# A fused attention and mixture-of-experts block: weights masked on two engines, first scores on two bank pairs, maxima written straight into the stacks

## Chip, cores and metric

One core of one Trainium2 chip. The metric is the device time of an execution in microseconds (us), lower is better; the median of three runs of the kernel before is 736.93 us (734.34 to 737.03).

## What is computed

The input x is 4 batches of 512 tokens with 256 features, f32. Two residual branches, each `x = x + layernorm(f(layernorm(x)))`:

- f is causal attention with 16 heads of 16 features: `qkv = x @ Wqkv`, rotary embedding of q and k, `softmax(mask(q k^T / 4)) v`, then `@ Wo`.
- f is a mixture of 32 experts of width 96, 8 per token: `scores = softmax(x @ wg.T)`, the best eight normalised to sum 1, and per expert `(silu(x @ w1) * (x @ v1)) @ w2`, weighted and added.

Products are made of f32 numbers split into a high part that TensorE reads at full rate and a low rest (names ending in h and l).

## The kernel before

**Work units.** The 2048 tokens are 16 tiles of 128 (four per batch). A tile is *projected*: statistics and normalised copy xn (VectorE with a power on GpSimd, lines 627 to 652), transposition, products with Wqkv into the bank pair AC (826), rotary embedding (663, 665, and 410 on GpSimd), transposition of q and k (854), a split into high and low (503, 671), and six DMAs of 128 KB that *spill* both to DRAM (two on ScalarE's queue, line 511; four on SyncE's, 300 and 305). Then a *group* of four heads of one batch is loaded back as two *stacks*, qs and ks, in which the three terms of the split product lie under one another on the partitions (318). There are 16 groups and four places for stacks.

A group is worked in five *waves* of up to 1024 columns (WAVES, line 40 on); a wave has one or two blocks that cross the causal diagonal. For wave n, `scores` (883) puts q k^T with a causal mask added by a matmul (864) into a bank pair, and VectorE takes the row maxima (681, 685). The 16 maxima per row of a group are split (693, 695), transposed (890), copied (527), and go by a DMA to DRAM (325) and by two more (332) into two extra rows of qs. With them `weigh` (909) computes the transposed scores minus their maximum, the mask again added by a matmul for each bank (864), ScalarE takes the exponential (517) and `weigh_values` (923) multiplies by v. Scores run LEAD = 9 waves ahead of weights. Before expert work starts, scores use the bank pair GU; from wave 44 they share SW with the weights.

When a batch's groups are through, its four tiles are *closed*: Wo, layernorm, residual, second layernorm, router logits, top 8 and gates. Then 24 *steps* of expert work per batch, 96 in all: a gate product and an up product of six matmuls of 512 columns each (984), tanh (572), the gate multiplications on VectorE (756, 760, 765), the split of the hidden values (579 on ScalarE, 446 on GpSimd), and twelve matmuls of 256 columns down into AC (1016), two steps later. Weights of each round of three steps are loaded (345, 347), copied high by ScalarE (563, 565) and subtracted by GpSimd (437, 440). At the end of a batch the sums are copied, normalised, added to x and stored (587, 770 to 781, 450, 456, 363).

**What sets the order.** The program is written as numbered slots H; in each slot every engine issues a fixed list of pieces, and semaphores order them across engines. Two slots are a wave (weights of wave n = H/2 in even slots, scores of wave n + 9 in odd ones) and, from slot 72, also an expert step. Tables at the top (lines 53 to 70) give the slots of the projections, closings, loads and finishes. The first seven tiles are projected every four slots from slot -46, the other nine every six from -10, two of them between the first nine scores (slots -17 to -1). Each engine and each DMA queue runs in the order of issue, so a waiting piece holds up what stands behind it: SyncE's loads of weights and stacks, its spills and its stores of maxima are one queue, and GpSimd's list is weights low, hidden low, finish, project, close.

Of the kernel before, what the change touches and what calls it, by code (L numbers as in the profile page):

```python
# [4 lines left out]
F32 = mybir.dt.float32  # L5
# [6 lines left out]
P = 128  # L12
# [43 lines left out]
TURN_QK = [7 if t < 7 and t != 3 else 5 for t in range(TILES)]  # L56
CLOSE_AT = [46 + 4 * i for i in range(4)] + [start + 5 * i for start in (88, 126, 168) for i in range(4)]
# [10 lines left out]
FINISH_AT = [STEP_AT[PER * b + PER + 1] + 1 for b in range(BATCHES)]  # L68
END = FINISH_AT[-1] + 8
# [14 lines left out]
def build(nc, x, wqkv, wo, wgT, w13, w2, ident, mask, rope, out):  # L84
    ctx = ExitStack()
    with ctx:
# [10 lines left out]
        max_dram = nc.dram_tensor("max_dram", (2, 2, 2, 2, SEQ), F32).ap()  # L97
# [33 lines left out]
        maxhl = sb("maxhl", [P, 2, 16])  # L131
# [40 lines left out]
        fin_rstd = sb("fin_rstd", [P, QT])  # L172

# [8 lines left out]
        def score_banks(n):  # L182
            return GU if n < EARLY else SW
# [23 lines left out]
        s_spill_q = [sem(f"s_spill_q{r}") for r in range(2)]  # L207
        s_spill_k = [sem(f"s_spill_k{r}") for r in range(2)]
        s_load = [sem(f"s_load{k}") for k in range(SLOTS_STACK)]
        v_ready = sem("v_ready")  # L210
# [4 lines left out]
        s_max_out = sem("s_max_out"); s_max_in = sem("s_max_in")  # L215
        weigh_psum = sem("weigh_psum")
        exp_done = sem("exp_done")
        pv_psum = sem("pv_psum")
# [32 lines left out]
        fin_scale = sem("fin_scale"); fin_norm = sem("fin_norm"); fin_ready = sem("fin_ready")  # L251
# [21 lines left out]
        def _(sp):  # L273
# [21 lines left out]
            def spill_rest(t):  # L295
# [3 lines left out]
                for m in (0, 1):  # L299
                    sp.dma_start(qk_dram[b, 1, :, m, cols].rearrange("(w p) t -> p w t", p=P),  # L300
                                 f32(qkTh[:, t % 2, 2:4])).then_inc(s_spill_k[t % 2], 16)
# [6 lines left out]
            def load_stacks(G):  # L308
                b, g, k = G // PERB, G % PERB, G % SLOTS_STACK
                for r in range(2):  # L310
                    for landed in (s_spill_q, s_spill_k, s_spill_low):
                        sp.wait_ge(landed[r], 32 * QT // 2 * (b + 1))
                wait(sp, weigh_psum, NWAVE * (G - SLOTS_STACK + 1))
                alone(sp)
                for which, stack in enumerate((qs, ks)):
# [50 lines left out]
            for H in SLOTS:  # L366
                n = H // 2
                if H % 2 and n % NWAVE == 2 and 0 <= (n + 3) // NWAVE < GROUPS:
                    store_maxima((n + 3) // NWAVE)
# [717 lines left out]
```

## Time and profile before

| | before |
|---|---|
| median of runs | 736.93 us |
| profiled execution | 734.38 us, of which the span from first to last instruction is 732.6 us |
| TensorE busy | 682.9 us (93%), mean granted clock 0.972 of full speed |
| VectorE busy | 488.3 us (67%) |
| GpSimd busy | 433.2 us (59%) |
| ScalarE busy | 316.7 us (43%) |
| chain that ended last | TensorE 72%, VectorE 9%, GpSimd 7%, issue 5%, DMA 3% |

PE is TensorE, PEld its weight loads, DVE VectorE, ACT ScalarE, POOL GpSimd, SP SyncE; SPq and ACTq are their DMA queues. Busy time of PE is modelled, so a busy PE is not PE at its peak; the granted clock says at which of two speeds (1.2 or 2.4 GHz) it ran. The chain is followed back from the last instruction to what released it.

### The profile page before, as it was taken

To read this page: it belongs to the slowest core of one execution; us is meant where nothing else is said; L and a number is where in the kernel's file an instruction comes from. 1 tells how busy PE (TensorE), PEld (TensorE's weight loads), DVE (VectorE), ACT (ScalarE), POOL (GpSimd) and SP (SyncE) were. 2 spreads that over 40 slices of the span, in tenths; PEclk is the share of its full clock that TensorE was granted. 3 is DMA by queue.
4 is the path that set the end of the run, shared out by engine and by line. 5 is a ranking of instruction groups with operands and counts; after the bars stand their busy time and mean duration, and the time that the engine had idled before them with its cause. 6 is when DMAs were issued, how large, how long until landed. Compare 5 with 4: busy or idle time off the path is not lost.

```text
span 732.6 us, 11871 instructions
## 1 busy us (share of the span) xinstructions
PE 682.9 (93%) x4148; PEld 495.4 (68%) x4148; DVE 488.3 (67%) x837; ACT 316.7 (43%) x530; POOL 433.2 (59%) x332
## 2 busy tenths in 40 slices
PE   6869979898899999999999999999799999999994
PEld 2534535455467776777677777778688788888884
DVE  4767747666568675648686565767755777867775
ACT  2303434634445354455444455544344444444441
POOL 2312111334155475855476776667999788898864
PEclk9979999978899999999999999999999999999998
DMA  3895645622463434353542324344434555455530
GB/s 119 221 255 162 161 122 132 160 84 46 91 187 100 128 101 125 111 142 100 137 140 73 111 88 132 111 130 122 137 112 140 147 165 157 140 178 158 165 81 29
DMA packets 78399, 95.26 MB, mean 130 GB/s; under 512 B 8868, under 2 KB 51364, under 8 KB 78340
## 3 DMA queue, kind: packets, MB, share of 16 engines
q1 hardware_dynamic: 69312, 89.45, 42.8%
q10 hardware_dynamic: 9028, 5.05, 2.3%
q8 instruction: 33, 0.54, 0.3%
q14 instruction: 26, 0.21, 0.1%
HBM read 79.20 MB, written 15.20 MB: 129 GB/s over the span
## 4 chain that ended last, share of the span: by engine, by line
PE 72%; DVE 9%; POOL 7%; issue 5%; DMA 3%; ACT 1%; SPq 1%; ACTq 0%; POOLq 0%; DVEq 0%
PE GU L984 31%; PE AC L1016 15%; PE OB L923 5%; PE AC L826 4%; PE SW L909 3%; PE SW L864 2%; PE SW L883 2%; PE SIDE L826 2%; POOL qkTl L446 2%; DVE negmax L685 2%; PE GU L883 2%; DMA qk_dram<-qkTl 1%; PE SIDE L820 1%; POOL sin_xnT L456 1%; POOL w13l L437 1%
## 5 line engine op out<-in xcount | busy, mean ns | idle before, releaser
L446 POOL TENSOR_TENSOR qkTl<-rope_cos,qkTh 128x512 fp32r<-128x512 f32 x96 | 130.5, 1359 | 112.2 <-ACT qkTh L579 111.9
L984 PE MATMUL GU<-xh,w13h 128*128 128x512 f32 x384 | 159.8, 416 | 4.4 <-DVE rope_cos L756 2.9
L984 PE MATMUL GU<-xl,w13h 128*128 128x512 f32 x384 | 151.5, 395 | 0.0
L984 PE MATMUL GU<-xh,w13l 128*128 128x512 f32 x384 | 151.4, 394 | 0.0
L437 POOL TENSOR_TENSOR w13l<-w13f,w13h 128x768 fp32r<-128x768 f32 x64 | 131.1, 2049 | 22.5 <-ACT w13h L563 22.5
L517 ACT ACTIVATE probs<-SW 128x1024 f32<-128x1024 f32 x80 | 82.1, 1026 | 120.6 <-PE SW L909 112.0
L572 ACT ACTIVATE rope_cos<-GU 128x512 f32<-128x512 f32 x96 | 57.4, 598 | 177.0 <-PE GU L984 165.2
L760 DVE TENSOR_TENSOR rope_cos<-rope_cos,wqkv_sb 128x512 f32<-128x512 f32 x96 | 125.7, 1309 | 3.3
L756 DVE SCALAR_TENSOR_TENSOR rope_cos<-rope_cos,GU 128x512 f32<-128x512 f32 x96 | 65.5, 683 | 59.0 <-ACT rope_cos L572 58.9
L984 PEld LDWEIGHTS GU<-xh,w13h 128*128 128x128 f32 x384 | 72.4, 189 | 24.1 <-issue 6.2
L984 PEld LDWEIGHTS GU<-xh,w13l 128*128 128x128 f32 x384 | 72.2, 188 | 17.1
L984 PEld LDWEIGHTS GU<-xl,w13h 128*128 128x128 f32 x384 | 72.5, 189 | 10.7
L765 DVE TENSOR_TENSOR rope_cos<-rope_cos,GU 128x512 f32<-128x512 f32 x96 | 66.0, 687 | 19.1 <-PE GU L984 13.5
L685 DVE TENSOR_REDUCE negmax<-SW 128x2 f32<-128x768 f32 (+2 forms) x44 | 36.5, 859 | 54.2 <-PE SW L883 54.2
L685 DVE TENSOR_REDUCE negmax<-GU 128x2 f32<-128x1024 f32 (+2 forms) x52 | 44.0, 873 | 35.6 <-PE GU L883 35.5
L440 POOL TENSOR_TENSOR w2l<-w2f,w2h 128x768 fp32r<-128x768 f32 x32 | 64.7, 2023 | 4.1 <-ACT w2h L565 4.1
L1016 PE MATMUL AC<-w2h,qkTh 128*128 128x256 f32 x384 | 65.8, 293 | 0.3 <-ACT qkTh L579 0.3
L579 ACT CAST qkTh<-rope_cos 128x512 fp32r<-128x512 f32 x96 | 58.8, 612 | 10.7 <-DVE rope_cos L765 10.6
L1016 PE MATMUL AC<-w2h,qkTl 128*128 128x256 f32 x384 | 61.9, 283 | 0.8 <-POOL qkTl L446 0.6
L1016 PEld LDWEIGHTS AC<-w2h,qkTh 128*128 128x128 f32 x384 | 55.6, 188 | 10.2 <-issue 2.9
L1016 PE MATMUL AC<-w2l,qkTh 128*128 128x256 f32 x384 | 61.3, 282 | 0.0
L410 POOL TENSOR_TENSOR rope_cos<-rope_cos,sin_xnT 128x512 f32<-128x512 f32 x16 | 21.1, 1320 | 58.8 <-DVE sin_xnT L665 58.8
(111 smaller groups left out, 976.5 us busy)
## 6 DMA issues: line engine op xcount, KB each, us to landing
w13f<-w SPq DMA_DIRECT2D x64, 384.0 KB, 3.4
w2f<-w SPq DMA_DIRECT2D x32, 384.0 KB, 3.6
wqkv_sb<-gT_dram SPq DMA_DIRECT2D x64, 192.0 KB, 3.3
wqkv_sb<-gT_dram SPq DMA_DIRECT2D x64, 128.0 KB, 3.6
qs<-qk_dram SPq DMA_DIRECT2D x32, 192.0 KB, 3.9
ks<-qk_dram SPq DMA_DIRECT2D x32, 192.0 KB, 4.8
qk_dram<-qkTh SPq DMA_DIRECT2D x32, 128.0 KB, 2.4
qk_dram<-qkTh ACTq DMA_DIRECT2D x32, 128.0 KB, 2.8
```

The source lines that it names most:

```text
L437: nc.gpsimd.tensor_tensor(w13l[:, r % 2, c], w13f[:, c], f32(w13h[:, r % 2, c]), ALU.subtract).then_inc(w_split[c], 1)
L440: nc.gpsimd.tensor_tensor(w2l[:, r % 2], w2f[:], f32(w2h[:, r % 2]), ALU.subtract).then_inc(w_split[c], 1)
L446: nc.gpsimd.tensor_tensor(hidl[:, s % 2], hid[:, s % 2], f32(hidh[:, s % 2]), ALU.subtract).then_inc(hidl_ready, 1)
L517: nc.scalar.activation(probs[:, n % RING], SW[:], ACTF.Exp).then_inc(exp_done, 1)
L572: nc.scalar.activation(hid[:, s % 2], GU[:, 0], ACTF.Tanh, scale=0.5).then_inc(tanh_ready, 1)
L579: nc.scalar.copy(hidh[:, s % 2], hid[:, s % 2]).then_inc(hidh_ready, 1)
L685: last = nc.vector.tensor_reduce(negmax[:, :, h, r], S[:, :, col:col + P * (r + 1)], AXX, ALU.max, negate=True)
L756: nc.vector.scalar_tensor_tensor(hid[:, s % 2], hid[:, s % 2], 1.0, GU[:, 0], ALU.add, ALU.mult).then_inc(silu_ready, 1)
L760: nc.vector.tensor_tensor(hid[:, s % 2], hid[:, s % 2], gateB[:, s % GRING], ALU.mult).then_inc(gated, 1)
L765: nc.vector.tensor_tensor(hid[:, s % 2], hid[:, s % 2], GU[:, 1], ALU.mult).then_inc(hid_ready, 1)
L984: last = nc.tensor.matmul(GU[:, part], w[:, r % 2, kc, (2 * j + part) * P:(2 * j + part + 1) * P], xx[:, kc, t0:t0 + SEQ], start=(kc == 0 ...
L1016: last = nc.tensor.matmul(AC[:, k // 2, (k % 2) * EMB:(k % 2 + 1) * EMB], hh[:, s % 2, k * P:(k + 1) * P], w[:, r % 2, j, :], start=(s % P ...
```

## The change

- From wave 36 on TensorE adds no mask to the weights; GpSimd sets the masked entries of the exponentials to zero with one `affine_select` of 128x256 per diagonal block, one slot after the exponential. The value product waits for it and stands behind the slot's gate product.
- Of the first nine scores every second goes to the bank pair AC. Tiles 0 to 6 are projected as before; tiles 7 to 15 every five slots from slot 0, and tile 7's products wait for the nine maxima.
- The maxima are laid out by bank, so that the transposed copy goes by two DMAs into the stacks, without DRAM.
- xn and its statistics come two slots sooner. Stack loads come a little sooner, group 0's in two halves; one spill moves from SyncE's to ScalarE's queue; the first three weight loads and some other loads are spread or moved.
- Batch 3 is closed ten slots later. Finishing: the normalisation moves from VectorE to ScalarE, in two halves three slots apart; the last batch is normalised straight from PSUM, added on VectorE and stored in three pieces.

```diff
+POOLED = 36
-FIRST, SWITCH = -54, 70
+FIRST, SWITCH = -56, 70
-PROJECT_AT = [-46 + 4 * t for t in range(7)] + [-10 + 6 * t for t in range(9)]
-BEFORE_W = 8
+BEFORE_W = 7
+PROJECT_AT = [-46 + 4 * t for t in range(BEFORE_W)] + [5 * t for t in range(TILES - BEFORE_W)]
+TURN_MAX = [10 * G - 5 if G else -7 for G in range(GROUPS)]
-CLOSE_AT = [46 + 4 * i for i in range(4)] + [start + 5 * i for start in (88, 126, 168) for i in range(4)]
+CLOSE_AT = [46 + 4 * i for i in range(4)] + [start + 5 * i for start in (88, 126, 178) for i in range(4)]
-LOAD_AT = [max(10 * (G - 3) + 1, SPILL_DONE[G // PERB]) for G in range(GROUPS)]
-X_AT = {-26: 2, -2: 3}
+LOAD_AT = [SPILL_DONE[0], -19, -6, 3] + [max(10 * (G - 3) - 1, SPILL_DONE[G // PERB]) for G in range(SLOTS_STACK, GROUPS)]
+X_AT = {-22: 2, 5: 3}
+PAIR_STEP = [3] * (BATCHES - 1) + [0]
...
         def score_banks(n):
+            if n < LEAD and n % 2:
+                return AC
             return GU if n < EARLY else SW
...
-                for m in (0, 2):
-                    nc.scalar.dma_start(qk_dram[b, 0, :, m, cols].rearrange("(w p) t -> p w t", p=P),
-                                        f32(qkTh[:, t % 2, 0:2])).then_inc(s_spill_q[t % 2], 16)
+                for k, m in ((0, 0), (0, 2), (1, 0)):
+                    nc.scalar.dma_start(qk_dram[b, k, :, m, cols].rearrange("(w p) t -> p w t", p=P),
+                                        f32(qkTh[:, t % 2, 2 * k:2 * k + 2])).then_inc(s_spill_high[t % 2], 16)
...
-            def store_maxima(G):
+            def place_maxima(G):
                 sp.wait_ge(maxT_ready, G + 1)
-                wait(sp, s_max_in, 32 * (G - 1))
-                alone(sp)
-                sp.dma_start(max_dram[G % 2].rearrange("c a h (i t) -> (c a h i) t", t=P), maxT[:]).then_inc(s_max_out, 16)
-
-            def load_maxima(G):
-                sp.wait_ge(s_max_out, 16 * G + 16)
                 alone(sp)
                 for par in range(2):
                     row = 64 * par + TERMS
-                    sp.dma_start(f32(qs[row:row + 2, G % SLOTS_STACK]), max_dram[G % 2, :, par]).then_inc(s_max_in, 16)
+                    sp.dma_start(f32(qs[row:row + 2, G % SLOTS_STACK]).rearrange("c h (i t) -> c (h i) t", t=P),
+                                 maxT[16 * par:16 * par + 16]).then_inc(s_max_in, 16)
...
-                if H == -14:
+                if H == 24:
                     load_close()
-                if H == 14:
-                    for c in range(CHUNKS):
-                        load_weights(0, c)
+                if H in (13, 23, 33):
+                    load_weights(0, H // 10 - 1)
...
+            def mask_weights(n):
+
+                G, b, g, w = wave(n)
+                pool.wait_ge(exp_done, n + 1)
+                for h, r, col in WAVES[w]:
+                    diagonal = probs[:, n % RING, :, col:col + P]
+                    last = nc.gpsimd.affine_select(diagonal, diagonal, [[0, 2], [1, P]], ALU.is_ge, 0.0,
+                                                   base=0, channel_multiplier=-1)
+                last.then_inc(masked, 1)
...
             for H in SLOTS:
+                if H % 2 and POOLED <= H // 2 < LAST_WAVE:
+                    mask_weights(H // 2)
...
+            def final_affine(b, pair):
+                act.wait_ge(fin_shifted, 2 * b + pair + 1)
+                if b == LAST and pair == 0:
+                    act.wait_ge(s_out, 32 * LAST)
+                for i in range(2 * pair, 2 * pair + 2):
+                    sums = ybuf[:, i] if b < LAST else AC[:, pair, i % 2 * EMB:(i % 2 + 1) * EMB]
+                    nc.scalar.activation(ybuf[:, i], sums, ACTF.Identity, bias=fin_shift[:, i:i + 1], scale=fin_rstd[:, i:i + 1]
+                                         ).then_inc(fin_norm, 1)
...
-                if step == -6:
+                if step == -8:
...
-                if step == -4:
+                if step == -6:
                     dve.wait_ge(ln1_scale, t + 1)
...
+            def last_add(pair):
                 for i in range(2 * pair, 2 * pair + 2):
-                    nc.vector.tensor_scalar(ybuf[:, i], ybuf[:, i], fin_mv[:, i, 0:1], fin_rstd[:, i:i + 1],
-                                            ALU.subtract, ALU.mult).then_inc(fin_norm, 1)
+                    dve.wait_ge(fin_norm, QT * LAST + i + 1)
+                    nc.vector.tensor_tensor(ybuf[:, i], ybuf[:, i], xt[:, QT * LAST + i], ALU.add).then_inc(fin_ready, 1)
...
+                    if t == BEFORE_W:
+                        pe.wait_ge(max_done, LEAD)
                     product(AC[:, 0], xnT[:, t % 2], wqkv_sb[:, :, 0:2 * EMB]).then_inc(qk_psum, 1)
...
-                wait(pe, max_done, n)
+                wait(pe, max_done, n if n >= LEAD else n - 1)
...
-                for par in range(2):
-                    add_masks(SW[:, par], [col for h, r, col in WAVES[w]], mask_b, ident_b)
-                for h, r, col in WAVES[w]:
+                if n < POOLED:
+                    for par in range(2):
+                        add_masks(SW[:, par], [col for h, r, col in WAVES[w]], mask_b, ident_b)
+                for e, (h, r, col) in enumerate(WAVES[w]):
...
                 pe.wait_ge(exp_done, NWAVE * (G + 1))
+                wait(pe, masked, NWAVE * (G + 1) - POOLED)
...
                 for s, step in at_slot(H, STEP_AT):
                     if step == 0 and s < STEPS:
                         gate_product(s)
+                if H % 2 == 0 and n % NWAVE == 0 and POOLED < n <= LAST_WAVE:
+                    weigh_values(n // NWAVE - 1)
```

## Rows read from the trace of the kernel before

**Rows 1.** Windows: length, then busy us (xcount) of PE, PEld, DVE, ACT, POOL; clock.

```profile
0.00:64.00 64.00, 47.09 (x175) 24.81 (x175) 40.15 (x94) 13.84 (x30) 16.92 (x23) 0.89 0.68 192
64.00:193.50 129.50, 115.80 (x783) 61.70 (x782) 81.92 (x179) 58.30 (x93) 33.55 (x37) 0.91 0.46 118
193.50:474.30 280.80, 279.53 (x1813) 203.19 (x1813) 188.27 (x316) 138.59 (x225) 172.78 (x131) 1.00 0.41 118
474.30:718.30 244.00, 235.61 (x1353) 201.79 (x1353) 171.30 (x234) 104.29 (x180) 203.23 (x136) 1.00 0.46 139
```

**Rows 2.** Line 517, the exponentials: count, min/median/max ns, first and last start.

```profile
L517 ACT ACTIVATE probs<-SW x80: 1024/1026/1038, 64.2 to 474.3; 128x1024 f32<-128x1024 f32 x80
```

**Rows 3.** Timeline (start, length, us): group 0's load, first score and maximum; wave 36.

```profile
31.66 0.80 SPq L318 DMA_DIRECT2D qs<-qk_dram  x2
...
37.47 0.28 PE L864 MATMUL GU<-mask_b,ident_b 128*128 128x128 bf16 x2 [1.67 <-DMA ks<-qk_dram]
...
38.23 1.23 DVE L685 TENSOR_REDUCE negmax<-GU 128x2 f32<-128x1024 f32 x1 [1.08 <-PE GU L883]
...
193.50 1.03 ACT L517 ACTIVATE probs<-SW 128x1024 f32<-128x1024 f32 x1 [2.19 <-PE SW L909]
```

**Rows 4.** Windows, the stretch of the first nine scores.

```profile
37.40:62.00 24.60, 19.59 (x75) 9.46 (x75) 16.07 (x30) 2.92 (x7) 3.01 (x4) 0.72 0.77 214
```

**Rows 5.** Groups of PE by shape, 64 to 193.5 us: busy us, mean ns.

```profile
L826 PE MATMUL AC<-wqkv_sb,sin_xnT 128*128 128x512 f32 x28 | 13.8, 615 | 0.0
...
L826 PE MATMUL AC<-wqkv_sb,sin_xnT 128*128 128x256 f32 x28 | 7.8, 401 | 0.0
...
L854 PE MATMUL SIDE<-ident_f,rope_cos 128*128 128x128 f32 x32 | 5.2, 285 | 0.0
```

**Rows 6.** The chain that ended last, 85 to 100 us: start, us, what.

```profile
90.31 4.67 DMA max_dram<-maxT
```

**Rows 7.** Timeline: a tile's spills on ACT's queue; PE at wave 10.

```profile
26.76 0.99 ACTq L511 DMA_DIRECT2D qk_dram<-qkTh  x2
...
97.07 0.40 PE L864 MATMUL SW<-ident_b,mask_b 128*128 128x128 bf16 x2 [3.60 <-DMA qs<-max_dram]
```

**Rows 8.** Timeline of PE, masks and weight products of two waves.

```profile
382.75 0.28 PE L864 MATMUL SW<-ident_b,mask_b 128*128 128x128 bf16 x2
382.97 0.50 PE L909 MATMUL SW<-qs,ks 50*128 50x512 f32 x2
...
391.09 0.40 PE L864 MATMUL SW<-ident_b,mask_b 128*128 128x256 bf16 x2
391.42 0.51 PE L909 MATMUL SW<-qs,ks 50*128 50x384 f32 x4
```

**Rows 9.** Groups of POOL and DVE by shape, 193.5 to 474.3 us.

```profile
L437 POOL TENSOR_TENSOR w13l<-w13f,w13h 128x768 fp32r<-128x768 f32 x29 | 56.6, 1951 | 20.2 <-ACT w13h L563 20.2
L446 POOL TENSOR_TENSOR qkTl<-rope_cos,qkTh 128x512 fp32r<-128x512 f32 x42 | 54.9, 1307 | 76.1 <-ACT qkTh L579 75.8
...
L427 POOL TENSOR_SCALAR y_sb<-xt,post_mv,post_rstd 128x256 f32<-128x256 f32 x8 | 10.3, 1288 | 0.8
L421 POOL TENSOR_TENSOR xt<-xt,y_sb 128x256 f32<-128x256 f32 x8 | 7.0, 873 | 8.1 <-DVE y_sb L720 8.1
...
L416 POOL TENSOR_TENSOR post_rstd<-post_var,half 128x1 f32<-128x1 f32 x8 | 4.5, 563 | 5.9 <-DVE post_var L632 5.9
...
L760 DVE TENSOR_TENSOR rope_cos<-rope_cos,wqkv_sb 128x512 f32<-128x512 f32 x43 | 48.2, 1122 | 1.5
L765 DVE TENSOR_TENSOR rope_cos<-rope_cos,GU 128x512 f32<-128x512 f32 x43 | 29.5, 686 | 8.8 <-PE GU L984 7.2
```

**Rows 10.** Windows, where batch 3 closes and batch 1 is finished.

```profile
500.00:580.00 80.00, 72.40 (x409) 61.38 (x408) 54.08 (x105) 33.80 (x65) 71.01 (x57) 1.00 0.40 123
```

**Rows 11.** Timeline of the tail: the copies out of PSUM and the last adds.

```profile
723.39 1.07 ACT L587 COPY sin_xnT<-AC 128x512 f32<-128x512 f32 x2 [1.95 <-PE AC L1016]
...
727.08 2.86 POOL L456 TENSOR_TENSOR sin_xnT<-sin_xnT,xt 128x256 f32<-128x256 f32 x4
```

More of the change, by code:

```diff
@@ L362, in store_out @@
                 sp.wait_ge(fin_ready, QT * b + 2 * pair + 2)
+                if b == LAST and pair == 1:
+                    sp.dma_start(out[b, 2 * P:3 * P, :], ybuf[:, 2]).then_inc(s_out, 16)
+                    return
                 sp.dma_start(out[b, 2 * pair * P:(2 * pair + 2) * P, :].rearrange("(t p) e -> p t e", p=P),
@@ L393, in _ @@
                 for b, step in at_slot(H, FINISH_AT):
-                    if step in (3, 4):
-                        store_out(b, step - 3)
-            sp.wait_ge(s_out, 16 * 2 * BATCHES)
+                    for pair in range(2):
+                        if step == 4 + PAIR_STEP[b] * pair:
+                            store_out(b, pair)
+            sp.wait_ge(s_out, 16 * (2 * BATCHES + 1))
         @block.gpsimd
@@ L465, in _ @@
                 for b, step in at_slot(H, FINISH_AT):
-                    if step in (1, 2):
-                        final_scale(b, step - 1)
-                    if step in (2, 3):
-                        final_add(b, step - 2)
+                    for pair in range(2):
+                        if step == 1 + PAIR_STEP[b] * pair:
+                            final_scale(b, pair)
+                        if step == 3 + PAIR_STEP[b] * pair and b < LAST:
+                            final_add(b, pair)
                 for t, step in at_slot(H, PROJECT_AT):
@@ L603, in _ @@
                 for b, step in at_slot(H, FINISH_AT):
-                    if step == 0:
-                        copy_sums(b, 0)
-                        copy_sums(b, 1)
+                    for pair in range(2):
+                        if step == 0 and b < LAST:
+                            copy_sums(b, pair)
+                        if step == (3 + PAIR_STEP[b] * pair if b < LAST else 2 + pair):
+                            final_affine(b, pair)
+                    if step == 5 and b == LAST:
+                        act.wait_ge(fin_ready, TILES)
+                        nc.scalar.dma_start(out[b, 3 * P:4 * P, :], ybuf[:, 3]).then_inc(s_out, 16)
                 for t, step in at_slot(H, PROJECT_AT):
@@ L800, in _ @@
                 for b, step in at_slot(H, FINISH_AT):
-                    if step in (1, 2):
-                        final_stats(b, step - 1)
-                    if step in (2, 3):
-                        final_norm(b, step - 2)
+                    for pair in range(2):
+                        if step == 1 + PAIR_STEP[b] * pair:
+                            final_stats(b, pair)
+                        if step == 2 + PAIR_STEP[b] * pair:
+                            final_shift(b, pair)
+                        if step == 3 + pair and b == LAST:
+                            last_add(pair)
                 for t, step in at_slot(H, PROJECT_AT):
```

98 lines of the change are left out of this document (56 added, 42 removed).

## Prediction

> **What bounds the kernel now.** I read the stages first, because the engines' shares over the whole span hide that TensorE (PE) is limited in different ways. Four windows [rows 1] are cut at events: wave 0's exponential starts at 64.2 us, the last of the 80 at 474.3 us [rows 2], and wave 36's at 193.5 us [rows 3], beside the first expert step.
> - 0 to 64: PE busy 47.1 of 64 us. A latency chain of projections, spills to DRAM, stack loads, first scores.
> - 64 to 193.5: PE busy 115.8 of 129.5 us, granted clock 0.91; part of that busy time runs at 1.2 instead of 2.4 GHz. 36 waves, 3.6 us each.
> - 193.5 to 474.3: PE busy 279.5 of 280.8 us at clock 1.00. PE bounds it: each instruction taken away shortens it. POOL, 172.8 us, has room.
> - 474.3 to 718.3: PE 235.6, POOL 203.2 of 244 us.
> - From 718.3 to the span's end at 732.6: 14.3 us of tail.
>
> **First scores on two bank pairs.** Stack group 0's loads are issued at 31.66 us, the first score starts at 37.47 us, released by that load, and its maximum at 38.23 us takes 1.23 us on VectorE (DVE) [rows 3]. One bank pair serves each score in turn, so score and maximum alternate; two projections also stand between them in PE's order. From 37.4 to 62 us, DVE is busy 16.07 of 24.6 us, PE's clock is 0.72 [rows 4]. With GU and AC in turn, and both projections moved behind wave 0, DVE sets the pace. Upper bound: all the DVE work that stands there now, 16.1 us, though the two rope stages in it leave. Lower: nine maxima at 1.23 = 11.1 us. I take 14, nearer the upper one, because tile 6's low half, the cut of the maxima and two tiles' statistics stay in the queue. Group 0's load is cut in two and x's third batch is issued after it: the first score may come 0 to 2 us sooner; I take 1. Wave 0 then starts at 36.5 + 14 = 50.5 us instead of 64.2: **13.7 us gained**, bounds 11 to 17. PE at 1.2 GHz there would make a score about as long as a maximum; that is the lower end.
>
> **Two projections join the next stage.** Seven tiles were projected from 64 to 193.5 us; now nine. One costs 13.8/7 = 1.97 us (query-key products), 7.8/7 = 1.11 (values), 5.2/8 = 0.65 (four transposes) [rows 5] and about half the last for the other two: 4.1 us. Two cost 8.2 us if PE bounds the stage; its 13.7 us idle [rows 1] could take some. I take **7 us lost** (4 to 8.2). xn two slots sooner leaves its DVE and POOL instructions unchanged, and they no longer stand behind the previous tile's rope: part of why I take 7. If that cover is gone, PE waits some tenths per tile.
>
> **Maxima straight into the stacks.** The DRAM round trip goes: per group one store and two loads on SP's queue become two writes. It was normally hidden. Once three weight loads were issued just ahead, the store took 4.67 us and PE stood 3.60 us [rows 6, 7], then ran slow. Those loads now go out one at a time, at slots 13, 23 and 33. **5 us gained** (0 if the direct write meets other traffic, to 6). SP no longer blocks on the store's landing, so the spills and stack loads behind it leave earlier. load_close and x's last batch pass group loads on SP; their users stand tens of slots later: nothing, at the price of a few us if late.
>
> **One more spill on ScalarE (ACT).** Two DMAs occupy ACT's queue 0.99 us [rows 7], one 0.5; nine tiles in this stage make 4.5 us ahead of exponentials which PE awaits. Between 0 (ACT is busy 58 of 129.5 us [rows 1]) and 4.5 I take **1 lost**. SP issues one fewer.
>
> **Masks off TensorE.** Waves 36 to 79 lose two mask matmuls each. Start to start they hold PE 382.97 - 382.75 = 0.22 us with one block, 391.42 - 391.09 = 0.33 with two [rows 8]. 17 waves have one block, 27 two: 3.7 + 8.9 = **12.6 us** at most; a floor of half that, if the switch of operands stays with the next matmul.
> In return POOL gets 71 selects of 128x256. The trace shows none. From below 0.56 us (POOL's single-column power op), from above 1.29 (one input, two per-partition scalars, 256 columns); the two-input op of that size takes 0.87 [rows 9]. I take 0.85, one simple operation per element: 60 us. POOL then has 172.8 + 60 = 233 of some 268 us, so on average it keeps up. Not while a batch closes: 2.5 steps of 1.31 + 1.95 us plus 4 selects (3.4) plus a closed tile (1.29, twice 0.87, two powers of 0.56: 4.1) fill 15.7 us, about what PE needs. The masks wait on exponentials in POOL's order; behind them stand low weights and low hidden halves, which PE's expert products await, and each group's value product awaits its fifth mask, though it was moved behind a gate product (1.4 us). I charge 5 us of such stalls (0 to 12.6): **7.5 net**.
> DVE shares something with POOL: the gate multiplication with two SBUF operands averages 1.122 us where the same shape with a PSUM operand takes 0.686 [rows 9]. More POOL work adds to that, but DVE is busy 188 of 281 us there [rows 1]; inside the 5.
> The Trainium skill (GPSIMD Engine Reference, section 1, Specifications) says POOL's SBUF interface is shared with VectorE and contends with two-SBUF-input instructions; the trace agrees, by 1.122 against 0.686 us. Its section 4.1 calls one-input work there roughly line-rate: my estimate from its 1.2 GHz is 0.21 us and a dispatch per select, the stalls would be near 0 and the whole sum about 5 us better. The one-input row, 1.29 us, speaks against it.
>
> **Closing and finishing.** From 500 to 580 us PE is idle 7.6 of 80 us while POOL is busy 71.0 [rows 10]: closing tiles of batch 3, finishing batch 1 and splitting weights meet. Batch 3 closes ten slots later, the finish runs in two halves and its normalisation moves from DVE to ACT; POOL's total stays. **2.5 us gained** (-3 to 5): most of the excess only moves.
>
> **Tail.** Copy from 723.39, POOL's four adds 2.86 us from 727.08 [rows 11], then the output. Statistics now read PSUM directly (the first copy, 0.5 us, goes); adds on DVE pipeline with ACT instead of queueing on POOL (about 1.2 us). **1.7 gained** (0.5 to 3).
>
> **Sum.** 13.7 - 7 + 5 - 1 + 7.5 + 2.5 + 1.7 = 22.4 us. The profiled execution took 734.38 us, span 732.6 plus 1.8 around it; that gives 712.0. The median of runs is 2.5 us above it: **714.5, rounded 714**.
>
> **Rivals.**
> 1. *POOL becomes the bound (slower).* Place: 193.5 to 474 us. At 2 us a select, POOL needs 172.8 + 142 = 315 us, 34 more than the stage now, against 14.9 gained elsewhere: 736.9 + 34 - 14.9 = 756. It decides from (280.8 + 14.9 - 172.8)/71 = 1.73 us. For: a new instruction, not in the trace. Against: every 256-column row on POOL is at most 1.29. Chance 0.08.
> The skill's same page opens by calling POOL the wrong engine for ordinary elementwise arithmetic, about half VectorE's speed; by that rule the select would cost more here than PE's 0.2 to 0.3 us, as in this rival, but PE is the bound and POOL has slack [rows 1].
> 2. *The masks give nothing back.* At about 1.3 us a select, POOL is full (172.8 + 92 of 268 us) and stalls eat the 12.6: 736.9 - 14.9 = 722. For: POOL is full at each close even at 0.85. Against: slots of slack before the consumers. Chance 0.22.
> 3. *The early start is given back.* The stage to wave 36 costs 8.2 us more, the three ACT DMAs cost 4.5, slow clock returns and no round trip is saved: 13.7 - 8.2 - 4.5 + 0 = 1 instead of 10.7, so 724. For: clock 0.91 there. Against: the 3.60 us stall has a named cause that goes. Chance 0.15.
> 4. *Everything lands:* 17 - 5 + 6 + 12.6 + 4 + 2.5 = 37, 700. Chance 0.10.
> 5. *Nothing that sets the end moves:* 735 to 738, if wave 36 still waits as late for the gates and POOL cancels the masks. Chance 0.05.
>
> **Numbers.** The forecast has 0.40. A measurement can tell about 0.5% (3.7 us) from no change: faster 0.87 (forecast, rivals 2 to 4), same 0.05, slower 0.08. The range, from 701 (rival 4 almost whole) to 730 (rivals 2 and 3 together), leaves out rivals 1 and 5 and a tip of 4.
>
> **What would show it.** Wave 0's exponential near 50.5 us, wave 36's near 183, the last near 456 (6.4 us per wave from 36 on, now 6.5); no 3.6 us wait for maxima; selects near 0.85 us, POOL 230 to 240 us in that stage; PE idle from the finish of batch 1 to the end of the close under 7 us; a tail under 13 us. I am wrong if selects exceed 1.3 us, PE waits for POOL before value products, or wave 36 comes after 190.

## The result and the profile after

The changed kernel takes 726.99 us (median of four runs, 724.55 to 728.01) against 736.98 for the kernel before in the same runs: a ratio of 0.986, interval 0.9817 to 0.9903. It is faster by 10.0 us; 22.4 were forecast, and 727 lies in the range of 701 to 730. The profiled execution took 724.55 us, its span 722.8 us, 9.8 less than before.

The stages of the kernel after, cut at the same events as [rows 1] (windows: length, then busy us of PE, PEld, DVE, ACT and POOL, clock):

```profile
0.00:53.00 53.00, 36.93 (x151) 20.43 (x151) 35.47 (x82) 11.75 (x25) 14.28 (x20) 0.89 0.69 194
53.00:195.00 142.00, 123.83 (x803) 65.66 (x804) 88.06 (x191) 59.87 (x97) 35.59 (x40) 0.89 0.48 121
195.00:468.40 273.40, 271.99 (x1727) 198.17 (x1728) 175.08 (x314) 141.24 (x230) 202.52 (x200) 1.00 0.42 120
468.40:710.40 242.00, 235.18 (x1352) 201.87 (x1353) 169.08 (x231) 108.50 (x188) 203.30 (x139) 1.00 0.46 142
710.40:722.80 12.40, 4.79 (x31) 3.92 (x29) 6.27 (x18) 2.55 (x5) 3.79 (x4) 0.89 0.13 42
```

The events themselves, on the exponentials' line (the answer to [rows 2]) and in the timeline (wave 36):

```profile
L534 ACT ACTIVATE probs<-SW x80: 1023/1026/1032, 53.0 to 468.4; 128x1024 f32<-128x1024 f32 x80
```

```profile
195.01 1.03 ACT L534 ACTIVATE probs<-SW 128x1024 f32<-128x1024 f32 x1 [1.88 <-PE SW L960]
```

Wave 0 comes 11.1 us sooner (64.17 to 53.02), wave 36 1.5 us *later* (193.50 to 195.01): the stage between them grew from 129.3 to 142.0 us and ate the whole head start. From wave 36 to wave 79 the kernel gains 7.4 us (280.8 to 273.4), in the expert stage behind them 2.0, in the tail 1.9. So the 10 us come from the masks, the closing and the tail; the start, the maxima and xn together gave nothing.

**The start.** The first scores go out as forecast, but DVE does not set their pace (timeline, then the window of that stretch):

```profile
34.92 0.28 PE L909 MATMUL GU<-mask_b,ident_b 128*128 128x128 bf16 x2
...
38.52 0.39 PE L909 MATMUL GU<-mask_b,ident_b 128*128 128x256 bf16 x2 [1.28 <-DMA ks<-qk_dram]
...
40.80 0.69 DVE L701 TENSOR_TENSOR qkTl<-SW,qkTh 128x512 fp32r<-128x512 f32 x1 [2.05 <-DMA qk_dram<-qkTl]
...
46.51 0.39 PE L909 MATMUL AC<-mask_b,ident_b 128*128 128x128 bf16 x2 [2.50 <-DMA ks<-qk_dram]
```

```profile
35.00:52.00 17.00, 10.34 (x56) 5.19 (x54) 12.79 (x21) 1.85 (x5) 1.82 (x2) 0.67 0.85 232
```

The first score starts at 34.92 us, 2.5 sooner than in [rows 3]. DVE is busy 12.79 of the next 17 us; PE waits 1.28 us for the second half of group 0's load and 2.50 us for group 1's, and DVE 2.05 us until a spill has landed, with the next maxima behind it. Wave 0 follows 18.1 us after the first score, not 14.

**From wave 0 to wave 36** PE waits for other things than before (waits of PE for the same step: total, times, longest; before, from 64 to 193.5 us, then after, from 53 to 195). The 3.60 us stall of [rows 7] is gone, and the maxima of the scores have taken its place:

```profile
PE GU L864 <- DVE negmax L685: 1.6, 5, 0.6
```

```profile
PE GU L909 <- DVE negmax L715: 7.5, 6, 1.8
```

**The masks.** The selects on POOL (count, min/median/max ns, first and last start; then the group from 195 to 468.4 us), and PE around a weight product with no mask in front of it (timeline; two blocks):

```profile
L445 POOL TENSOR_SCALAR_AFFINE_SELECT probs<-probs x71: 396/408/952, 196.1 to 473.2; 128x256 f32<-128x256 f32 x71
```

```profile
L445 POOL TENSOR_SCALAR_AFFINE_SELECT probs<-probs 128x256 f32<-128x256 f32 x69 | 34.5, 517 | 14.0 <-ACT probs L534 14.0
```

```profile
387.10 0.40 PE L1036 MATMUL GU<-xh,w13l 128*128 128x512 f32 x1
387.43 0.50 PE L960 MATMUL SW<-qs,ks 50*128 50x384 f32 x4
```

A select takes 0.52 us on average, half of them 0.408 or less; POOL is busy 202.5 of 273.4 us. PE is idle 1.4 us in that whole stage, and no wait of PE there names a select.

**Closing and tail.** In the stretch of [rows 10], PE's idle time fell from 7.6 to 3.6 us. The tail is the last window above, 12.4 us against 14.3:

```profile
500.00:580.00 80.00, 76.41 (x434) 65.50 (x433) 52.59 (x100) 37.31 (x70) 73.48 (x58) 1.00 0.44 138
```

### The profile page after: what moved, and what is told of

Read it like the earlier page. It is cut to its first block, busy times and chain, and to the rows that moved or that the text cites. A ratio compares the mean times of both kernels' runs of the same rounds, so it can differ in the third digit from the quotient of the medians.

```text
span 722.8 us, 11746 instructions
## 1 busy us (share of the span) xinstructions
PE 672.7 (93%) x4060; PEld 490.0 (68%) x4060; DVE 474.0 (66%) x833; ACT 323.9 (45%) x544; POOL 459.5 (64%) x399
## 4 chain that ended last, share of the span: by engine, by line
PE 75%; DVE 8%; POOL 8%; issue 5%; ACT 2%; DMA 2%; ACTq 1%; SPq 0%; DVEq 0%; POOLq 0%
PE GU L1036 32%; PE AC L1068 16%; PE AC L869 6%; PE OB L975 5%; PE SW L960 4%; POOL qkTl L461 3%; PE SW L933 2%; DVE negmax L715 2%; PE SIDE L869 2%; POOL w13l L452 2%; PE SW L909 2%; PE GU L933 1%; PE SIDE L863 1%; DMA ks<-qk_dram 1%; PE GU L909 1%
## 5 line engine op out<-in xcount | busy, mean ns | idle before, releaser
L452 POOL TENSOR_TENSOR w13l<-w13f,w13h 128x768 fp32r<-128x768 f32 x64 | 126.6, 1978 | 19.2 <-ACT w13h L580 19.2
L790 DVE TENSOR_TENSOR rope_cos<-rope_cos,wqkv_sb 128x512 f32<-128x512 f32 x96 | 112.8, 1175 | 3.3
L869 PE MATMUL AC<-wqkv_sb,sin_xnT 128*128 128x512 f32 (+1 forms) x128 | 55.5, 562 | 3.7 <-ACT sin_xnT L511 2.3
```

The costliest lines, as they stand in the source:

```text
L452: nc.gpsimd.tensor_tensor(w13l[:, r % 2, c], w13f[:, c], f32(w13h[:, r % 2, c]), ALU.subtract).then_inc(w_split[c], 1)
L790: nc.vector.tensor_tensor(hid[:, s % 2], hid[:, s % 2], gateB[:, s % GRING], ALU.mult).then_inc(gated, 1)
L869: last = nc.tensor.matmul(dst, a[:, c], w[:, c], start=(c == 0), stop=(c == KC - 1))
```

## The experiments

All are the changed kernel with the edit shown. The table has the start of the exponentials of waves 0, 36 and 79 and the end of the span, from each profiled execution; the time is the median of the runs, the ratio that to the kernel before in the same set of runs. Runs of one kernel lie 1.6 to 7.1 us apart, so a difference of a us or two between single executions says little by itself.

| kernel | median us | ratio (interval) | wave 0 | wave 36 | wave 79 | span |
|---|---|---|---|---|---|---|
| before | 736.98 | 1 | 64.17 | 193.50 | 474.34 | 732.6 |
| after | 726.99 | 0.986 (0.9817 to 0.9903) | 53.02 | 195.01 | 468.39 | 722.8 |
| e1 third spill on SyncE | 726.11 | 0.9818 (0.9778 to 0.9859) | 53.39 | 194.25 | 469.19 | 723.7 |
| e2 even slots | 722.56 | 0.977 (0.9739 to 0.9802) | 54.17 | 192.40 | 467.38 | 721.9 |
| e3 statistics a slot later | 718.53 | 0.9721 (0.9689 to 0.9753) | 54.41 | 188.86 | 462.24 | 716.7 |
| e4 old start | 718.00 | 0.9707 (0.9677 to 0.9736) | 62.19 | 187.52 | 462.20 | 716.7 |
| e5 masks on TensorE | 735.18 | 0.9996 (0.9981 to 1.0011) | 53.15 | 195.48 | 476.56 | 731.1 |
| e6 e3, all masks on POOL | 723.91 | 0.982 (0.9754 to 0.9886) | 53.98 | 194.48 | 467.85 | 722.4 |
| e7 e2 and e3 | 718.42 | 0.9739 (0.9656 to 0.9822) | 53.87 | 187.42 | 462.35 | 716.8 |
| e8 e4, old place of xn | 721.19 | 0.9775 (0.9707 to 0.9843) | 66.04 | 190.52 | 465.38 | 719.8 |
| e9 e3, batch 3 closed at 168 | 721.56 | 0.979 (0.9763 to 0.9816) | 54.25 | 188.86 | 462.21 | 719.8 |
| e10 e3, weight loads together | 718.95 | 0.9754 (0.9728 to 0.978) | 54.18 | 188.93 | 463.79 | 718.2 |
| e11 first scores in GU and SW | 717.36 | 0.973 (0.9705 to 0.9754) | 58.98 | 184.74 | 459.59 | 714.0 |
| e12 e10, maxima by DRAM | 719.10 | 0.9757 (0.9714 to 0.98) | 54.21 | 189.01 | 463.91 | 718.4 |
| e13 e4, both by the old way | 724.85 | 0.9805 (0.9746 to 0.9865) | 61.70 | 193.85 | 468.80 | 723.2 |
| e14 e11, statistics a slot later | 720.78 | 0.9762 (0.9703 to 0.982) | 61.50 | 187.17 | 460.56 | 715.0 |

### What the stage to wave 36 lost

Three suspects first: the third spill on ScalarE's queue, tiles five slots apart against waves of two, and the new place of the statistics.

**e1.**

```diff
-                for k, m in ((0, 0), (0, 2), (1, 0)):
+                for k, m in ((0, 0), (0, 2)):
```

with the third again on SyncE.

> The changed kernel with the third high spill back on SyncE's queue. In the changed kernel wave 36's exponential starts at 195.0 us although wave 0's starts at 53.0. Queue theory (the third DMA on ScalarE's queue, up to 1.8 us for three where two took 0.99, holds up the exponentials of nine tiles): wave 36 comes 3 to 5 us sooner, and the time falls by as much. Order theory (VectorE's statistics stand behind the rope between two maxima; TensorE waits for a maximum ahead of every second projection, and its products then run at 1.2 GHz): under 1 us. Volume theory (two more projections are simply 8 us of TensorE work): no change.

Wave 36 moves by 0.8 us, the median by 0.9, and the span of the profiled execution goes 0.9 the other way: nothing that can be told from no change, though the queue is longer (timeline of ScalarE in the kernel after: the third DMA ends just ahead of an exponential that the profile shows waiting for nothing else):

```profile
145.89 1.78 ACTq L528 DMA_DIRECT2D qk_dram<-qkTh  x3
147.78 1.02 ACT L534 ACTIVATE probs<-SW 128x1024 f32<-128x1024 f32 x1 [1.99 <-issue]
```

**e2.**

```diff
-PROJECT_AT = [-46 + 4 * t for t in range(BEFORE_W)] + [5 * t for t in range(TILES - BEFORE_W)]
+PROJECT_AT = [-46 + 4 * t for t in range(BEFORE_W)] + [10 * (t // 2) + 4 * (t % 2) for t in range(TILES - BEFORE_W)]
```

> The changed kernel with tiles 7 to 15 projected at slots 0, 4, 10, 14, 20 and so on instead of every five: as many per group of waves, but each starts in an even slot, so that its products stand ahead of the score that waits for a maximum. Order theory: the waits of TensorE for maxima from 53 to 195 us (7.5 us) shrink to some 2 us, the query-key products keep 2.4 GHz, wave 36 comes 4 to 8 us sooner. Queue theory and volume theory: wave 36 within 1.5 us of 195.

2.6 us at wave 36: part of the loss, less than expected.

**e3.** POOL's power and DVE's two steps of a projection one slot later, so one slot sooner than in the kernel before instead of two:

```diff
-                if step == -7:
+                if step == -6:
...
-                if step == -8:
+                if step == -7:
...
-                if step == -6:
+                if step == -5:
```

> The changed kernel with statistics, power and xn of the projections one slot later (7, 6 and 5 slots ahead instead of 8, 7 and 6): the statistics (0.85 us on VectorE) then stand behind the next maximum, not ahead of it. Order theory: the wait ahead of every second projection (1.2 to 2.0 us) loses 0.8 us and with it some of the slow clock; wave 36 comes 3 to 6 us sooner. Queue and volume theory: within 1 us of 195.

6.1 us at wave 36 and 8.5 in the median: the largest loss of the three. The two timelines show how. After:

```profile
60.11 0.69 DVE L693 TENSOR_TENSOR rope_cos<-AC,rope_sb 128x512 f32<-128x512 f32 x1
60.72 0.74 DVE L695 TENSOR_TENSOR sin_xnT<-AC,rope_sb 128x256 f32<-128x256 f32 x2
61.38 0.42 DVE L657 BATCH_NORM_STATS2 ln_stat<-xt 128x6 f32<-128x256 f32 x1
...
62.24 1.23 DVE L715 TENSOR_REDUCE negmax<-GU 128x2 f32<-128x1024 f32 x1
...
63.52 0.39 PE L909 MATMUL GU<-mask_b,ident_b 128*128 128x256 bf16 x2 [1.76 <-DVE negmax L715]
...
64.83 3.58 PE L869 MATMUL AC<-wqkv_sb,sin_xnT 128*128 128x512 f32 x4
```

and e3:

```profile
61.56 0.75 DVE L695 TENSOR_TENSOR sin_xnT<-AC,rope_sb 128x256 f32<-128x256 f32 x2
...
62.22 1.22 DVE L715 TENSOR_REDUCE negmax<-GU 128x2 f32<-128x1024 f32 x1
...
63.35 0.42 DVE L657 BATCH_NORM_STATS2 ln_stat<-xt 128x6 f32<-128x256 f32 x1
...
63.49 0.39 PE L909 MATMUL GU<-mask_b,ident_b 128*128 128x256 bf16 x2 [0.89 <-DVE negmax L715]
...
64.80 1.88 PE L869 MATMUL AC<-wqkv_sb,sin_xnT 128*128 128x512 f32 x4
```

In the kernel after, DVE's list runs from one slot to the next: rope, a later tile's statistics, then the maximum that PE awaits: 0.86 us (61.38 to 62.24) ahead of it. PE waits 1.76 us instead of 0.89, and the query-key products behind that wait take 3.58 us instead of 1.88, at about half speed. The windows from 64 to 68 us say the same, after and e3:

```profile
64.00:68.00 4.00, 4.00 (x13) 1.85 (x14) 1.98 (x3) 0.84 (x2) 0.00 (x0) 0.60 0.27 74
```

```profile
64.00:68.00 4.00, 4.00 (x24) 2.12 (x22) 3.80 (x9) 1.33 (x3) 0.55 (x1) 1.00 0.29 78
```

Granted clock 0.60 after a wait of 1.76 us, 1.00 after one of 0.89. The place comes back with every second tile: the waits are 1.76, 1.37, 1.37 and 1.37 us, in e3 0.89, 0.56, 0.56 and 0.57. Behind the first three the products take 3.58, 3.50 and 3.37 us, behind the fourth 1.88 like all four in e3. Longer waits (3.2 us in all: 7.5 against 4.3) and slower products (4.8) make 8.0, near the 7.5 by which the stage differs (142.0 to 134.5). That the clock fell because of the longer waits is what this suggests; it was not tried by itself, and the fourth wait shows that a wait of 1.37 us does not always bring it.

**e7**, both edits together:

> Later statistics and even slots together. With later statistics alone TensorE still waits 4.3 us for maxima between 50 and 193 us. Order theory: even slots cover these with the products; wave 36 at 185 to 187 instead of 188.9, the time 2 to 4 us below 718.5. If the two remedies take away the same wait: within 1 us of 718.5.

Wave 36 is 1.4 us sooner than in e3, and the stage to wave 79 1.5 us longer; the median is that of e3. Even slots add nothing that lasts once the order on DVE is right.

Where the 1.5 us go can be read, and it bears on the column of wave 36. In every kernel PE waits 1.5 us for a maximum just ahead of that wave. Behind it the granted clock is 1.00 in the kernel after, e3, e6, e9 and e14, and 0.92 or 0.93 in the nine others with POOL masks from wave 36 on. The windows from wave 36 to wave 40, after and e1, have the same 110 matmuls and differ by 1.5 us:

```profile
195.01:215.78 20.77, 20.26 (x110) 14.05 (x111) 13.49 (x19) 11.09 (x16) 13.60 (x14) 1.00 0.58 147
```

```profile
194.25:216.55 22.30, 21.80 (x110) 15.19 (x111) 13.52 (x19) 11.10 (x16) 13.60 (x14) 0.93 0.50 139
```

So those nine give some 1.5 us back: of what e1 and e2 gain at wave 36, nothing and 1.0 us are left at wave 79. Why the clock falls in some and not in others stays open.

### Whether the new start is worth anything

**e4.** The old tables of the start and one bank pair; xn sooner, direct maxima, spread weight loads, masks and finishing kept:

```diff
-BEFORE_W = 7
-PROJECT_AT = [-46 + 4 * t for t in range(BEFORE_W)] + [5 * t for t in range(TILES - BEFORE_W)]
+BEFORE_W = 8
+PROJECT_AT = [-46 + 4 * t for t in range(7)] + [-10 + 6 * t for t in range(9)]
...
-X_AT = {-22: 2, 5: 3}
+X_AT = {-26: 2, -2: 3}
...
-            if n < LEAD and n % 2:
-                return AC
...
-                wait(pe, max_done, n if n >= LEAD else n - 1)
+                wait(pe, max_done, n)
```

> The changed kernel with the start of the kernel before: one bank pair for the first scores, projections every four and then every six slots from -10, old slots of the early loads. The direct maxima, the third DMA on ScalarE's queue and the sooner xn stay. If the new start brings nothing: wave 0 near 64, wave 36 at 188 to 190 us (193.5 before, less the 3.6 us wait for maxima and the slow products behind it, plus 0 to 1 for the DMA), the time 5 to 7 us below the changed kernel's. If the new start is worth part of its 11 us at wave 0: wave 36 later than 195 and the time above the changed kernel's.

718.0 us: 9 less than the changed kernel, and the same as e3, which has the new start. The stage from wave 0 to wave 36, in e3 and in e4:

```profile
54.40:188.90 134.50, 120.86 (x803) 65.79 (x804) 87.04 (x191) 59.95 (x98) 35.70 (x39) 0.90 0.51 127
```

```profile
62.20:187.50 125.30, 113.55 (x779) 61.08 (x780) 82.41 (x179) 58.10 (x92) 33.61 (x37) 0.92 0.49 123
```

The two projections that joined, with the closer spacing of the tiles that came with them, cost 9.1 us of length and 7.3 of busy PE; the start gains 7.8. It is a wash even with the statistics in the right place.

**e8**, e4 with xn, its power and its statistics where they were before the change:

```diff
-                if step == -7:
+                if step == -5:
...
-                if step == -8:
+                if step == -6:
...
-                if step == -6:
+                if step == -4:
```

> The kernel with the old start (718.0 us, wave 36 at 187.5) with statistics, power and xn where they were before the change (6, 5 and 4 slots ahead). With six slots between projections the sooner place was free of the rope, the old one has xn behind it (TensorE waited 2.7 us for xn before). Order theory: 2 to 4 us slower, wave 36 at 190 to 191. If the place of xn matters only with five slots: within 1 us.

Three us slower, but not in the stage to wave 36, which takes 124.5 us against 125.3: wave 0 is already 3.9 later. The sooner xn is a gain between the first nine scores. With xn in its old place PE waits there for the xn of tiles 7, 8 and 9 (waits of PE in e8 from 30 to 66 us: total, times, longest); in e4 it never does. The longest of the three is xn behind a low half on DVE that waits 2.56 us for a spill.

```profile
PE SIDE L861 <- DVE xn L680: 4.7, 3, 2.6
```

In the stage behind wave 0, with tiles six slots apart, waits for maxima and waits for xn change places: 3.6 and 0 us in e4, 1.6 and 1.9 in e8. The expectation had the loss of 2 to 4 us right; its reason holds ahead of wave 0.

**e11.** If the volume is the loss, a start with two bank pairs that keeps the projections should win. From wave 3 on, first scores take GU and SW in turn; AC stays free for tiles 7 and 8, which go back to slots -10 and -4:

```diff
-            if n < LEAD and n % 2:
-                return AC
+            if 3 <= n < LEAD and n % 2:
+                return SW
```

> The changed kernel with its first scores from wave 3 on turn by turn in GU and SW rather than GU and AC, so that AC stays free for the projections 7 and 8, which go back into the start; the rest as in the changed kernel, the statistics a slot sooner included. If the loss of the new start is the volume of the two projections in a stage where TensorE is full: wave 0 at 55 to 57, wave 36 at 181 to 184, 711 to 715. If two bank pairs bring nothing that lasts, or if the statistics in their new place cost their 6 us whatever stands in the start: wave 36 at 187 or later and 717 or more.

Between the two: wave 36 at 184.7, just past the first theory's bound, and the median at the second's. The stage to wave 36 is as short as e4's (125.8 us) with the two projections back in the start and the tiles six slots apart; volume and spacing were not parted. But the start gains only 3.2 us over e4, and the span 2.7. The medians of e3, e4 and e11 do not part them. All three beat both kernels; e11 has the shortest span.

**e14**, e11 with the edit of e3:

> The kernel with the first scores in GU and SW (717.4; wave 0 at 59.0, wave 36 at 184.7), with the statistics, the power and xn a slot later, as they were for 718.5 in the changed kernel. If the sooner place costs only with tiles five slots apart and gains with tiles six slots apart: the same or up to 3 us slower, 717 to 720. If it costs in either spacing: wave 36 at 180 to 182 and 713 to 715.

2.4 us later at wave 36, 1.0 longer in the span, 3.4 in the median. The stage from wave 0 to wave 36 is the same (125.8 and 125.7 us); wave 0 is 2.5 later, and between the first scores PE waits 2.6 us for xn, in e11 never. So the later place gains 7.5 us in a stage with tiles five slots apart, nothing in one with six, and loses between the first scores: the place of the statistics is good or bad by what stands next to it, not by being early.

### The maxima

**e10**, e3 with the three first weight loads together again:

```diff
-                if H in (13, 23, 33):
-                    load_weights(0, H // 10 - 1)
+                if H == 14:
+                    for c in range(CHUNKS):
+                        load_weights(0, c)
```

> The kernel with the statistics a slot later (718.5; wave 10 starts at 89.9), with the first three weight loads at slot 14 together again, as before the change. If spreading the loads is what took away the stall at the maxima near wave 10: TensorE waits there again for the row maxima's DMA, 3 to 4 us, wave 10 starts at 93 to 94, and some of it reaches the end: 720 to 722. If the maxima written straight into the stacks took it away: wave 10 within 0.5 us of 89.9 and the time 718 to 719.

**e12**, e10 with the DRAM round trip of the maxima restored:

```diff
-                sp.dma_start(f32(qs[row:row + 2, G % SLOTS_STACK]).rearrange("c h (i t) -> c (h i) t", t=P),
-                             maxT[16 * par:16 * par + 16]).then_inc(s_max_in, 16)
+                sp.dma_start(max_dram[G % 2].rearrange("a c h (i t) -> (a c h i) t", t=P), maxT[:]).then_inc(s_max_out, 16)
...
+                    sp.dma_start(f32(qs[row:row + 2, G % SLOTS_STACK]), max_dram[G % 2, par]).then_inc(s_max_in, 16)
```

> The kernel with the first three weight loads at slot 14 together (719.0; wave 5 at 72.0, wave 10 at 89.8, wave 36 at 188.9), with the row maxima going through DRAM again: one store and, a slot later, two loads, as before the change. If the term of 5 us for the maxima holds: TensorE waits near wave 10 for the maxima's load, 3 to 4 us, wave 10 comes at 93 to 95, and 3 to 5 us reach the end, 722 to 724. If the stage makes good such a stall later (its idle time has other owners): wave 10 late all the same, wave 36 within 1.5 us of 188.9 and the time 718 to 720.

Neither costs anything: 719.0 and 719.1 against 718.5, wave 10 at 89.8 and 89.9. Both theories about the stall fall, and so, it seems, does the term of 5 us.

**e13**, the same two edits on e4, that is with the old slots:

> The kernel with the old start (718.0; wave 5 at 77.3, wave 10 at 94.8, wave 36 at 187.5), with the row maxima going through DRAM and the first three weight loads at slot 14 together, both as before the change. If the 3.6 us stall belongs to the old slots, in which the weight loads go out just ahead of the maxima's store: TensorE waits near wave 10 for the maxima's load again, wave 10 comes at 98 to 99, and 3 to 5 us reach the end, 721 to 723. If the stall was never worth that (as with the new slots, where both edits were undone for nothing): wave 36 within 1 us of 187.5 and 718 to 719.

Here the stall is back, and worth 6.3 us at wave 36 (187.52 to 193.85), 6.5 in the span: more than either theory said, though wave 10 comes at 96.7, not 98. The stage from wave 0 to wave 36 has 3.9 us more idle PE than e4's and 2.9 more busy PE for the same 779 matmuls. The issues on SyncE's queue in the timeline, e12 first (weights, then the store and the loads of the maxima):

```profile
77.27 1.45 SPq L355 DMA_DIRECT2D w13f<-w  x2
78.76 0.45 SPq L357 DMA_DIRECT2D w2f<-w  x1
82.97 0.34 SPq L335 DMA_DIRECT2D max_dram<-maxT  x1
84.45 0.59 SPq L342 DMA_DIRECT2D qs<-max_dram  x2
```

and e13, with PE's wait behind it:

```profile
85.82 0.96 SPq L310 DMA_DIRECT2D qk_dram<-qkTl  x2
86.83 2.05 SPq L353 DMA_DIRECT2D w13f<-w  x2
88.92 0.43 SPq L355 DMA_DIRECT2D w2f<-w  x1
89.47 0.40 SPq L333 DMA_DIRECT2D max_dram<-maxT  x1
93.46 0.56 SPq L340 DMA_DIRECT2D qs<-max_dram  x2
...
95.58 0.40 PE L914 MATMUL SW<-ident_b,mask_b 128*128 128x128 bf16 x2 [3.65 <-DMA qs<-max_dram]
```

In e13 the store follows the first weight load by 2.6 us and the loads behind it come 4 us later; in e12 the store follows by 5.7 us and is through in 1.5. With tiles six slots apart, tile 10's spill falls in slot 14 itself (8 + 6), ahead of the weight loads in SyncE's list, and they go out right behind it (85.82, 86.83); five apart, the spills fall in slots 11 and 16, and the weights are away well before the store. So the new slots alone avoid the coincidence, and with the old ones the maxima's path or the spreading must. Which of those two is needed there was not tried.

### The masks and the closing

**e5.**

```diff
-POOLED = 36
+POOLED = 80
```

> The changed kernel with all 80 waves masked on TensorE (the bound from which POOL masks set to 80), nothing else. If the masks are what shortened waves 36 to 79 from 280.8 to 273.4 us: that stage takes 280 to 281 us again, wave 36 stays at 195, the time is 7 to 8 us above the changed kernel's. If the stage was shortened by something else (value products behind the gate product go back too), less than 4 us.

The masks are worth 8.2 us in the median and 7.7 between waves 36 and 79 (281.1 to 273.4); without them the change is worth nothing at all. The edit also moves the value products back in front of the gate product. That explains nothing of it: PE is idle 1.3 us in this stage and 1.4 in the kernel after, and the difference is busy time, 279.8 us to 272.0, of 1813 matmuls to 1727 (e5):

```profile
195.50:476.60 281.10, 279.82 (x1813) 203.35 (x1814) 187.62 (x314) 140.60 (x230) 172.75 (x131) 1.00 0.41 118
```

PE at a weight product of two blocks in e5 (timeline):

```profile
393.07 0.40 PE L1036 MATMUL GU<-xh,w13l 128*128 128x512 f32 x1
393.31 0.40 PE L909 MATMUL SW<-ident_b,mask_b 128*128 128x256 bf16 x2
393.64 0.51 PE L960 MATMUL SW<-qs,ks 50*128 50x384 f32 x4
```

From the gate matmul to the product 0.57 us, and 0.33 in the kernel after (387.10 to 387.43): a pair of two blocks saves 0.24, not the 0.33 from mask to product. With one block (0.22 in [rows 8], the same 0.24 ahead of it) it saves 0.13. 17 x 0.13 + 27 x 0.24 = 8.7 us, near the 7.7 measured.

**e6**, on e3, all waves masked by POOL:

```diff
-POOLED = 36
+POOLED = 0
```

> The kernel with later statistics (718.5 us, wave 0 at 54.4, wave 36 at 188.9) with all 80 waves masked by POOL. If a pair of masks is worth 0.17 us of TensorE wherever it is nearly full, as from wave 36 on (7.4 us over 44 waves): 36 waves give 6 us, wave 36 at 183, the time 712 to 713. If the value products now wait for POOL (a select of 0.5 us or two behind each fifth exponential, about 1 us for each of seven groups): nothing, or up to 3 us slower.

Slower by 5.4 us, all of it between waves 15 and 36 (wave 15 starts at 107.75 us, 107.58 in e3), where PE waits for selects (107 to 195 us):

```profile
PE OB L975 <- POOL probs L445: 4.2, 4, 1.6
```

That is more than either theory said. There the value product stands right behind the matmuls of `weigh`, and the select it waits for is only a slot behind its exponential; behind wave 36 a gate product stands between. That this is the reason is read from the order, not tried.

**e9**, on e3, batch 3 closed as early as before the change:

```diff
-CLOSE_AT = [46 + 4 * i for i in range(4)] + [start + 5 * i for start in (88, 126, 178) for i in range(4)]
+CLOSE_AT = [46 + 4 * i for i in range(4)] + [start + 5 * i for start in (88, 126, 168) for i in range(4)]
```

> The kernel with the statistics a slot later (718.5), with batch 3 closed at slot 168 again, as before the change. If the later closing is what brought the 2.0 us between step 43 and step 95: some 2 us of it go, 720.5, and the idle time of the close stands again as in the kernel before. If those 2 us come from elsewhere (the order of the finishing steps that follow the masks): 718 to 719.

3.0 us slower in the median, 3.1 in the span, all behind wave 79: the later closing gained more than the 2.0 us that showed. PE's wait for POOL's low weights, 1.3 us in the kernel before, is back; from 484 to 594 us PE is idle 6.8 us, in e3 5.3, and its clock is 0.98 instead of 1.00.

## Why the prediction was wrong

Right in sign and in what bounds the stages behind wave 36, wrong by 12.4 us, all of it ahead of that wave (forecast at 183, came at 195; the bound set for being wrong was 190). The four terms ahead of it were to gain 13.7 - 7 + 5 - 1 = 10.7 us. The traces give 11.1 for the start, 4.0 for the old stage without its stall (129.3 us before, 125.3 in e4) and -16.7 for what the new start put into it: -1.5.

- **First scores on two bank pairs:** 13.7 forecast, 11.1 measured. The first score came earlier than taken, but DVE was not the pace: PE waited 3.8 us for stack loads and DVE 2.05 us for a spill. In the stretch of [rows 4] PE waited for a load only ahead of the first score (1.67 us), and DVE for no spill.
- **Two projections join the next stage: the step that failed.** Its 7 us (4 to 8.2) became 16.7 (142.0 us against e4's 125.3). The two projections and the closer spacing cost 9.1 (e4 to e3), above the upper bound: 7.3 of it is busy PE, and the stage's idle time took none of it. Another 7.5 (142.0 against e3's 134.5) came from a sentence that was given as a reason *for* the low figure: the statistics "no longer stand behind the previous tile's rope". With tiles five slots apart every second tile's statistics stand right behind a rope, of the tile two before, and ahead of the maximum that PE awaits. I had read which engine the moved instructions occupy, and not what they are put in front of; "if that cover is gone, PE waits some tenths per tile" was the right size for the wait (0.9 us) and left out the products at half speed behind it (1.7 us). e3 recovers 6.1 of it at wave 36.
- **Maxima straight into the stacks:** 5 forecast. With the old slots it is 6.3 (e13); with the new slots nothing (e12), since the new spacing removes the coincidence by itself. Row and mechanism were right, but the new slots end that stall by themselves, so beside them the direct path earns nothing.
- **One more spill on ACT:** 1 forecast, e1 cannot tell it from nothing.
- **Masks off TensorE:** 7.5 net forecast, 7.4 came (7.7 by e5), by luck: two errors cancel. No stall of 5 us came: the select takes 0.52 us, not 0.85, POOL 202.5 us, not 233. And the gross is 8, not 12.6: some 0.1 us of each pair stays ahead of the weight product (0.33 us behind the gate matmul, where the mask came after 0.24), as the floor of 6.3 that I named supposed. The Trainium skill (GPSIMD Engine Reference, section 4.1, Engine selection) has one-input work on POOL at roughly line rate; my estimate from it, 0.21 us and a dispatch, is nearer to the quickest select here (0.396) than the row of 1.29 us that I set against it. What part is dispatch no run here shows. The same page of the Trainium skill (section 1, Specifications) has POOL share its SBUF interface with VectorE instructions of two SBUF inputs. I let more POOL work add to DVE's. Here the gate multiplication became shorter, not longer: 913 ns with the selects, 1099 without (e5).
- **Closing and finishing:** 2.5 forecast, 2.0 measured (e9: 3); **tail** 1.7 and 1.9. The idle time in the close went as said (7.6 to 3.6 us).

Of the rivals, the third (*the early start is given back*, 724) is what happened, but in part for other reasons: its term for ACT's DMAs did not appear, its slow clock did, and the projections cost twice its 8.2. As it assumes, the masks paid what was forecast. POOL was never the bound (rival 1), and the masks did not go for nothing (rival 2).

## What to carry to other kernels

Work moved out of a stretch that waits on latency into one that is nearly full cost its whole length there; count it at the full stage's price before counting the head start. When a step is moved in a list that an engine works in order, look up what now stands *behind* it in the same slot, and who awaits that. And when a change cures one stall in two ways, book the gain once: undo each cure on both the old and the new order before crediting either.

## What the runs showed of the hardware

- An `affine_select` of 128x256 f32 on POOL took 0.396 to 0.952 us, 0.408 in the median, a third of the two-scalar operation of the same shape [rows 9].
- DVE's gate multiplication with two SBUF operands (43 and 41 of them, from 195 to 468.4 us, groups of DVE) is quicker beside the selects, after and e5; why was not tried:

```profile
L790 DVE TENSOR_TENSOR rope_cos<-rope_cos,wqkv_sb 128x512 f32<-128x512 f32 x43 | 39.3, 913 | 1.5
```

```profile
L790 DVE TENSOR_TENSOR rope_cos<-rope_cos,wqkv_sb 128x512 f32<-128x512 f32 x41 | 45.1, 1099 | 1.4
```

- A 16 KB store took 1.4 us to land with the first weight load 5.7 us ahead of it on the queue, and 3.9 us with it 2.6 us ahead (e12, e13).
- A pair of mask matmuls of two blocks between other matmuls holds PE 0.33 us start to start, and taking it out saves 0.24 (after and e5).
- The same wait of PE (1.5 us, ahead of wave 36) is followed by a granted clock of 1.00 over the next four waves in five of the kernels with POOL masks there and of 0.92 or 0.93 in nine, which costs 1.5 us.
